# Audio tower on one core: half 0's first layer ahead of its gate, fewer filler products, and another way to the last sum

### Which function is being tuned?

```python
# x: (64, 125, 16); patches of 16 steps, stride 8 -> 14 per item, 896 tokens of D = 64
y = einsum(patches, W) + b                       # K = 256
h = layernorm(y) * gamma + beta
q, k, v = (layernorm(h) @ W_ for W_ in (Wq, Wk, Wv))   # 8 heads
attn = sigmoid(einsum("bifh,bjfh->bijh", q, k) * 8)
h = h + relu(einsum("bijh,bjfh->bifh", attn, v) @ Wo)
x = layernorm(h)
topk_vals, topk_idx = top_k(x @ gate_w + gate_b, 2)    # 16 experts
topk_w = softmax(topk_vals)
e = relu(x @ w1[e] + b1[e]) @ w2[e] + b2[e]            # every expert: 64 -> 128 -> 64
yf = x + sum(topk_w * e[topk_idx])
h = h + (yf - mean(yf)) / sqrt(var(yf) + eps) * gamma + beta
```

### Which lines change?

PE issues embeddings 2 and 3 behind the folding of the query weights; drops eleven fillers in the middle, and has one more at the start; runs half 0's `layer1(0)` before its gate logits; and moves the half 1 gate products. ACT and DVE are reordered to match. The third layer norm's sums come from ACT for even tiles and from DVE for odd ones. GpSimd adds `xs2` to `acc` in place of `collect_base`; the constant is written by DVE. The last `layer2` is made in two column halves, in two banks, and the final collecting goes through two tiles and then the other two; both end parts take their squares from ACT.

```diff
@@ gpsimd
-                if 0 < p < SUMMED[h]:
+                if p < SUMMED[h]:
                     pool.wait_ge(dve_part, k + 1)
-                    if p > 1:
+                    if p == 0:
+                        pool.wait_ge(act_xs2, h + 1)
+                        nc.gpsimd.tensor_tensor(acc[0:D, h, :], acc[0:D, h, :], xs2[0:D, h * N:(h + 1) * N],
+                                                ALU.add).then_inc(pool_acc, 1)
+                    else:
@@ scalar
+            def third_squares(h):
+                act.wait_ge(pe_hc, h + 1)
+                square_sums(2, tiles(h)[0::2], lambda t: attended(h, 0)[:, t % TH // 2, 0:D + 1])
...
             move_o(0)
+            third_squares(0)
             sigmoids(1)
             third_norm(0)
+            move_y(1, 0)
             move_xs2(0)
-            move_y(1, 0)
             act.wait_ge(ld_rows, 16)
             hidden(0)
             gate_shares(0)
             move_o(1)
+            third_squares(1)
             hidden(1)
             move_gT(0)
+            third_norm(1)
             hidden(2)
-            third_norm(1)
             move_xs2(1)
             hidden(3)
+            gate_shares(1)
             hidden(4)
-            gate_shares(1)
...
             final_squares(1)
+            final_squares(2)
@@ vector
             gates_start(1)
-            gates_end(1)
+            gates_pick(1)
             for k in range(LAST):
+                if k == LAST - 1:
+                    dve.wait_ge(act_z, 2 * LAST)
+                    for n in (1, 2):
+                        nc.vector.memset(summed(n)[:, :, D:], ROOT).then_inc(dve_roots, 1)
                 gated(k)
+                if k == 0:
+                    gates_end(1)
...
-            final_moments(2)
-            dve.wait_ge(act_sq, len(SQUARES))
-            final_scaled(1)
-            final_scaled(2)
+            for n in (1, 2):
+                dve.wait_ge(act_sq, SQUARES.index((3, FINAL[n])) + 1)
+                final_scaled(n)
             finish(1)
             finish(2)
@@ tensor
-            keep_warm(4, 7)
+            keep_warm(5, 7)
...
-            for i in range(len(GROUPS)):
-                embed(i)
+            embed(0)
+            mm(bank[SHIFT2_BANK][:, 0:D + 1], tokbe.broadcast_to([D, ROW]), centre_mean, start=True,
+               stop=True).then_inc(pe_shift2, 1)
+            embed(1)
             pe.wait_ge(ld_qk, 16)
             fold_weights(qk_w, FOLD_BANK[0], pe_fold_qk)
+            embed(2)
+            embed(3)
             pe.wait_ge(ld_vo, 16)
             pe.wait_ge(dve_shift, 1)
             pe.wait_ge(dve_shift2, 1)
             fold_weights(vo_w, FOLD_BANK[1], pe_fold_vo)
-            pe.wait_ge(dve_y, 1)
-            keep_warm(2, E_BANK[0])
             pe.wait_ge(ld_const, 16)
             pe.wait_ge(act_a, 1)
             features_first(0)
-            keep_warm(2, E_BANK[0])
             pe.wait_ge(dve_a, 1)
             features_first(1)
             pe.wait_ge(dve_y, 4)
-            keep_warm(1, E_BANK[0])
...
             residual_base(0)
+            residual(0)
             pe.wait_ge(act_t, 4)
             pe.wait_ge(dve_t, 4)
-            scores(1, range(0, TH // 2))
-            residual(0)
-            scores(1, range(TH // 2, TH))
-            keep_warm(2, O_BANK[0][0])
+            scores(1, range(TH))
             attend(1)
-            keep_warm(1, SPARE)
             features_first2(0)
+            pe.wait_ge(ld_w1, 16)
             pe.wait_ge(dve_h1b, 2)
-            keep_warm(2, Z_BANK[0][1])
+            layer1(0)
             pe.wait_ge(ld_gw, 16)
             gate_logits(0)
-            pe.wait_ge(ld_w1, 16)
-            layer1(0)
...
             layer2(1)
+            layer1(3)
             gate_logits(1)
-            layer1(3)
             layer2(2)
             layer1(4)
+            layer1(5)
             gates_first(1)
-            layer1(5)
...
-                    collect_base(0)
                     pe.wait_ge(pool_acc, pool_sums(EP - 1))
-                    collect(0, acc[:, 0, :]).then_inc(pe_fin, 1)
-            layer2(LAST)
-            for n in (1, 2):
-                collect_base(n)
+                    collect(0, acc[:, 0, :], first=True).then_inc(pe_fin, 1)
+            layer2_last(0)
+            layer2_last(1)
             pe.wait_ge(dve_part, LAST)
             for n in (1, 2):
-                collect(n, part[:, (LAST - 1) % 3, :])
-            pe.wait_ge(pool_acc, pool_sums(LAST))
-            for n in (1, 2):
+                pe.wait_ge(dve_roots, n)
+                collect(n, part[:, (LAST - 1) % 3, :], first=True)
+                pe.wait_ge(pool_acc, pool_sums(LAST))
                 collect(n, acc[:, 1, :])
-            for n in (1, 2):
                 pe.wait_ge(dve_last, n)
                 collect(n, part[:, LAST % 3, :]).then_inc(pe_fin, 1)
```

More of the change, by code:

```diff
@@ L95, in audio_tower @@
         dev3 = sb("dev3", [T, NT, D])
-        twice = sb("twice", [T, NT, 2 * D + 1])
+        twice = sb("twice", [T, NT, 2 * D])
         h1b = sb("h1b", [T, NT, D])
@@ L132, in audio_tower @@
          dve_xff, dve_t, dve_ysb, dve_oT, dve_h1b, dve_xn2, dve_gap, dve_gate, dve_lg, dve_part, dve_last, dve_var,
-         dve_fin, dve_out) = (
+         dve_fin, dve_out, dve_roots) = (
              sem(n) for n in (
@@ L136, in audio_tower @@
                  "dve_xd", "dve_a", "dve_m", "dve_xff", "dve_t", "dve_ysb", "dve_oT", "dve_h1b", "dve_xn2", "dve_gap",
-                 "dve_gate", "dve_lg", "dve_part", "dve_last", "dve_var", "dve_fin", "dve_out"))
+                 "dve_gate", "dve_lg", "dve_part", "dve_last", "dve_var", "dve_fin", "dve_out", "dve_roots"))
         pool_idle, pool_half, pool_rstd, pool_acc = (
@@ L152, in audio_tower @@
                  (3, FINAL[2])]
-        SQUARES = [(0, GROUPS[0]), (0, GROUPS[1]), (1, GROUPS[0]), (0, GROUPS[2]), (1, GROUPS[1]), (0, GROUPS[3]),
-                   (1, GROUPS[2]), (1, GROUPS[3]), (3, FINAL[1])]
-        MOMENTS = [(2, tiles(0)), (2, tiles(1)), (3, FINAL[0]), (3, FINAL[2])]
+        SQUARES = [(0, GROUPS[0]), (0, GROUPS[1]), (1, GROUPS[0]), (1, GROUPS[1]), (0, GROUPS[2]), (0, GROUPS[3]),
+                   (1, GROUPS[2]), (1, GROUPS[3]), (2, tiles(0)[0::2]), (2, tiles(1)[0::2]), (3, FINAL[1]),
+                   (3, FINAL[2])]
+        MOMENTS = [(2, tiles(0)[1::2]), (2, tiles(1)[1::2]), (3, FINAL[0])]
         def root_made(n, ts):
@@ L177, in audio_tower @@
         LAST = len(STEPS) - 1
+        LAST_BANK = (OUT_BANK[LAST % 3], SPARE)
         def pool_sums(k):
-            return sum(0 < p < SUMMED[h] for h, p in STEPS[:k + 1])
+            return sum(p < SUMMED[h] for h, p in STEPS[:k + 1])
         def embedded(g):
@@ L226, in inverse_root @@
             def inverse_root(n, ts):
[L227 to L230, removed]
+                for part_ts in ((ts[0::2], ts[1::2]) if n == 2 else (ts,)):
+                    if (n, part_ts) in SQUARES:
+                        pool.wait_ge(act_sq, SQUARES.index((n, part_ts)) + 1)
+                    else:
+                        pool.wait_ge(dve_var, MOMENTS.index((n, part_ts)) + 1)
                 r, at = slice(0, ROW if n < 2 else T), slice(ts[0], ts[-1] + 1)
@@ L236, in _ @@
             for k, (h, p) in enumerate(STEPS):
-                if 0 < p < SUMMED[h]:
+                if p < SUMMED[h]:
                     pool.wait_ge(dve_part, k + 1)
-                    if p > 1:
+                    if p == 0:
+                        pool.wait_ge(act_xs2, h + 1)
+                        nc.gpsimd.tensor_tensor(acc[0:D, h, :], acc[0:D, h, :], xs2[0:D, h * N:(h + 1) * N],
+                                                ALU.add).then_inc(pool_acc, 1)
+                    else:
                         pool.wait_ge(pool_acc, pool_sums(k - 1))
-                    nc.gpsimd.tensor_tensor(acc[:, h, :], acc[:, h, :], part[:, k % 3, :],
-                                            ALU.add).then_inc(pool_acc, 1)
+                        nc.gpsimd.tensor_tensor(acc[:, h, :], acc[:, h, :], part[:, k % 3, :],
+                                                ALU.add).then_inc(pool_acc, 1)
                 if h == 1 and p == 2:
@@ L278, in third_norm @@
                     last = nc.scalar.activation(
-                        twice[:, t, 0:2 * D].rearrange("p (i d) -> p i d", d=D),
+                        twice[:, t, :].rearrange("p (i d) -> p i d", d=D),
                         attended(h, 0)[:, t % TH // 2, 1:D + 1].unsqueeze(1).broadcast_to([T, 2, D]), ACT.Copy,
@@ L332, in _ @@
             nc.scalar.copy(wf[:, 1, :], bank[WF_BANK[1]][:, 0:WIDE]).then_inc(act_wf, 1)
-            act.wait_ge(ld_apart, 16)
-            nc.scalar.copy(apart_j[:, :], apart_raw[:, 0:128])
-            nc.scalar.copy(apart_i[:, :], apart_raw[:, 128:]).then_inc(act_apart, 1)
             first_squares(0)
             first_squares(1)
-            second_squares(0)
-            first_squares(2)
-            second_squares(1)
```

(83 more changed lines are left out.)

### Where does the old version spend its time?

The page is one execution under the profiler, slowest core; times in us unless marked ns, Lnnn a source line. Parts: engine busy times, 40 slices in busy tenths (PEclk is TensorE's granted clock), DMA queues, the critical chain, the costliest instruction groups (busy, mean ns, idle before and its releaser), DMA issues.

```text
span 78.4 us, 1741 instructions
## 1 busy us (share of the span) xinstructions
PE 67.3 (86%) x652; PEld 37.5 (48%) x652; DVE 38.5 (49%) x144; ACT 35.9 (46%) x102; POOL 23.9 (30%) x31
## 2 busy tenths in 40 slices
PE   5899999899799969999937980999999999999700
PEld 2199999446248735576303610433324462327700
DVE  0212268495274157966332443843633664976180
ACT  0620678383472143461755065259495609470200
POOL 2000157642000022000500000489755285565160
PEclk9999999999999999999999999999999999999999
DMA  0899930000000000000003679910589920020002
GB/s 0 175 357 341 414 142 0 0 0 8 0 0 8 4 8 0 0 4 0 0 15 84 193 218 212 217 26 15 167 231 260 229 54 0 0 59 0 0 0 59
DMA packets 4861, 6.86 MB, mean 87 GB/s; under 512 B 1491, under 2 KB 4211, under 8 KB 4854
## 3 DMA queue, kind: packets, MB, share of 16 engines
q1 hardware_dynamic: 4246, 6.02, 27.5%
q10 hardware_dynamic: 608, 0.74, 3.3%
HBM read 6.47 MB, written 0.29 MB: 86 GB/s over the span
## 4 chain that ended last, share of the span: by engine, by line
PE 80%; ACT 5%; DVE 4%; DMA 3%; POOL 2%; issue 2%; POOLq 1%; DVEq 0%; ACTq 0%
PE bank L730 18%; PE bank L739 17%; PE bank L626 7%; PE bank L647 5%; PE bank L686 4%; PE bank L749 3%; PE bank L617 3%; DMA norm<-in_norm_dram 3%; PE bank L634 2%; ACT h1e L328 2%; POOL rstd L232 2%; PE bank L714 2%; PE bank L661 2%; PE bank L694 2%; PE bank L744 2%
## 5 line engine op out<-in xcount | busy, mean ns | idle before, releaser
L328 ACT ACTIVATE h1e<-bank,rows 128x448 f32<-128x448 f32 x32 | 18.0, 633 | 16.3 <-PE bank L730 16.3
L232 POOL TENSOR_TENSOR rstd<-var,mhalf 128x2 f32<-128x2 f32 (+2 forms) x13 | 9.9, 770 | 33.6 <-DVE var L431 19.3
L241 POOL TENSOR_TENSOR acc<-acc,part 128x448 f32<-128x448 f32 x12 | 13.6, 1133 | 17.7 <-DVE part L509 16.8
L730 PE MATMUL bank<-xs,w_sb 64*128 64x448 f32 x64 | 15.3, 571 | 0.0
L739 PE MATMUL bank<-h1e,w_sb 128*64 128x448 f32 x64 | 14.1, 555 | 0.0
L509 DVE SCALAR_TENSOR_TENSOR part<-bank,rows,gbc 128x448 f32<-128x448 f32 (+1 forms) x15 | 9.6, 650 | 8.4 <-PE bank L739 7.5
L730 PEld LDWEIGHTS bank<-xs,w_sb 64*128 64x128 f32 x64 | 5.6, 185 | 6.4 <-ACT h1e L328 4.2
L739 PEld LDWEIGHTS bank<-h1e,w_sb 128*64 128x64 f32 x64 | 3.7, 135 | 8.4 <-ACT h1e L328 5.7
L617 PE MATMUL bank<-idle 128*128 128x512 bf16 x16 | 6.0, 458 | 0.9 <-POOL idle L222 0.9
L626 PE MATMUL bank<-wf,xT 128*128 128x130 f32 x32 | 5.8, 362 | 0.0
L626 PEld LDWEIGHTS bank<-wf,xT 128*128 128x128 f32 x32 | 5.6, 274 | 0.1
(11 more groups left out here) (93 smaller groups left out, 83.0 us busy)
## 6 DMA issues: line engine op xcount, KB each, us to landing
gbc<-gates_dram SPq DMA_DIRECT2D x4, 448.0 KB, 6.3
w_sb<-in_w_dram SPq DMA_DIRECT2D x2, 512.0 KB, 6.1
gbc<-gates_dram SPq DMA_DIRECT2D x8, 112.0 KB, 2.9
gbc<-gates_dram SPq DMA_DIRECT2D x4, 224.0 KB, 3.9
qk_w<-in_qk_dram ACTq DMA_DIRECT2D x1, 384.0 KB, 4.2
vo_w<-in_vo_dram SPq DMA_DIRECT2D x1, 384.0 KB, 5.4
xT<-in_x_dram SPq DMA_DIRECT2D x2, 132.0 KB, 3.5
xT<-in_x_dram SPq DMA_DIRECT2D x1, 260.0 KB, 5.2
```

Of the source, the lines that this page charges most:

```text
L232: nc.gpsimd.tensor_tensor(rstd[r, n, at], var[r, n, at], mhalf[r, at], ALU.pow).then_inc(pool_rstd, 1)
L241: nc.gpsimd.tensor_tensor(acc[:, h, :], acc[:, h, :], part[:, k % 3, :], ALU.add).then_inc(pool_acc, 1)
L328: nc.scalar.activation(h1e[:, k % 3, i, :], bank[Z_BANK[k % 2][i]][:, 0:N], ACT.Relu, bias=b12T[:, 2 * p + i:2 * p + i + 1]).then_inc(act_ ...
L730: mm(bank[Z_BANK[k % 2][i]][:, 0:N], w1_sb[r, p, :], xs2[r, h * N:(h + 1) * N], start=True, stop=True).then_inc(pe_z, 1)
```

### How long did it take before?

| what | value |
|---|---|
| device time, median | 80.79 us |
| profiled execution: its own time | 80.21 us |
| its span | 78.4 us |
| PE busy | 67.3 us (86%) |
| DVE, ACT, POOL busy | 38.5, 35.9, 23.9 us |
| share of PE in the chain that ended last | 80% |
| PE busy from 32 to 38 us, at a granted clock of 1.00 | 6.00 us |
| PE idle before the first product that needs `gc` (3.15 us) | 0.33 us |
| 16 filler products of zeros, busy | 6.0 us |
| 64 matmul records each of `layer1`, `layer2`, busy | 15.3, 14.1 us |

### Did it help?

Faster: a run takes 8.7% less time than it did.

| | before | changed |
|---|---|---|
| executions measured with the change | 80.60, 80.79, 80.83, 80.86 us | 73.66, 73.89, 77.55, 78.77 us |
| median of them | 80.81 us | 75.72 us |
| ratio of times | | 0.9134, 95% interval 0.9098 to 0.9170 |
| span of the profiled execution | 78.4 us | 71.6 us |

The change is a gain. The changed kernel's times fall into two groups, 73.7 to 73.9 and 77.6 to 78.8 us, and its median of 75.72 us lies in the gap between them, where none of the four fell; the ratio compares only executions within 1.5% of the quickest of each kernel. So the gain is 6.8 us between the two profiled executions (by their spans), and 3.8 us between these medians.

The account below looks back on a forecast made before the run. The prediction took the kernel as bound by TensorE, busy 86% of the span. Its terms, 3.1 + 0.9 + 0.6 + 1.1 = 5.7 us, less 0.2 us, gave 5.5 us: 75.3 us, between 73.0 and 77.4 us.

Parts of the forecast that it names:

- The two waits in the middle: TensorE's half 1 transposes wait 1.76 us for normalisation, its gate transposes 2.08 us; reordering saves 3.1 us, leaving 0.7 us.
- The residual on GpSimd: GpSimd takes over adding the residual to the result, in slack, from products that cost TensorE 0.63 us twice.
- The fillers of the front: In the front, two pairs of filler products go, 0.54 and 0.43 us, with the next work ready: 0.9 us.
- Statistics and residual(0): Attention output statistics split between ScalarE and VectorE, residual(0) ahead of half 1's scores: 0.6 us, an estimate.
- The end: Residual products (0.63 us twice) and the last root's 0.72 us wait: 1.1 us counted of 2.0 us.
- The fear that shorter collecting may expose GpSimd's last sum: At the collecting, TensorE's shorter work may expose GpSimd's last sum; hence only 1.1 of 2.0 us counted.
- The broadcast gates: The gates' broadcast transfers move forward less than TensorE does; 0.2 us taken back from the gain.
- The clock: TensorE's instruction rate doubles during the embeddings; an earlier doubling gives up to 1.7 us more, chance one in four.
- The feared clock in the middle: Without eleven fillers TensorE's clock falls; 6.0 us of work between 32 and 38 us doubles, ending at about 81.3 us.

### Why was the prediction right?

**The outcome.** Forecast were 75.3 us (73.0 to 77.4) and faster with a chance of 0.93; the median was 75.72 us and the ratio 0.913. The main cause is the new order in the middle, as forecast: made alone in the kernel before, it gave 75.7 to 77.2 us where that kernel took 80.4 us at the least, and the stretch from `project(1)` to `layer2(3)` fell from 16.66 to 12.90 us. The second cause, in the quick executions, is that TensorE's clock happened to rise earlier: 2.48 us. That the median came so near to the forecast is partly luck: the terms that were counted gave 4.3 us for 5.5 us, and the median lies between a group of executions at 73.7 to 73.9 us and one at 77.6 to 78.8 us.

**The two waits in the middle.** Forecast were 3.1 us, with 0.7 us of waiting left; the stretch with them became 2.93 us shorter in the changed kernel, with 1.27 us of waiting left. The waits themselves gave 2.57 us; 0.36 us that the forecast didn't have came from TensorE's own products, more of which now stand in a row. What was left of the wait above the forecast was the last step of half 1's gates on VectorE, which took 1.05 us instead of 0.23 us while GpSimd added the residual.

**The residual on GpSimd** (its sum of `xs2` into `acc`, in place of two products) was forecast to run in slack. This step was wrong. It takes 0.44 us off the collecting of half 0 (1.37 us before, 0.93 us after), and costs 0.83 us on the path in the middle: with only the middle's order changed in the kernel before, where GpSimd doesn't add the residual, VectorE's step took 0.23 us and the stretch was shorter by just that.

**The fillers of the front.** Forecast were 0.9 us for two pairs of fillers, TensorE's products of zeros. All eleven that were dropped are together worth 0.67 us (the changed kernel with them back took 33.36 us from the end of the weight folding to `layer2(3)`, without them 32.69 us). ScalarE took some of what TensorE gave up: the mask casts had moved behind the folding and stood in the chain with 0.17 and 0.47 us.

**The front's order** (embeddings, shift product and folding now alternate) had been taken as free, and wasn't: with the clock rising at 10.0 us in both, the folding ended at 14.36 instead of 13.72 us. With the old order put back into the changed kernel, the next stretch, up to half 1's queries, took 6.97 us for 6.55 us, so that 0.4 of the 0.64 us come back there.

**Statistics and residual(0).** Forecast were 0.6 us. From the folding's end to `project(1)` the changed kernel gained 1.06 us, of which 0.67 us are the fillers, so 0.39 us are left for splitting the sums of the third layer norm, for issuing `residual(0)` earlier and for the reordering together. No run separates them.

**The end.** Forecast were 1.1 us of 2.0, and 0.97 us came (0.44 us at half 0, 0.53 us behind it). The size was right and one of its parts wrong: the last root at GpSimd had not waited 0.72 us behind the other. That is its own duration; its input was ready at 74.91 us and it began at about 74.98 us. It takes 0.70 us after the change as well, and ahead of it GpSimd now waits 0.47 us for ScalarE's squares. At half 0 the gain is that of the two products of `collect_base`, which had taken 0.63 us; the 0.53 us at the end are the sum of several edits (the other two products, the last `layer2` in column halves, the squares on ScalarE) that no run separates. The fear that shorter collecting may expose GpSimd's last sum came true in part: in the quick profile it ended at 65.35 us, when TensorE's product ahead of it ended at 65.34 us, but in an execution of 79.13 us TensorE waited 0.44 us for it.

**The broadcast gates.** 0.2 us were set aside, since their transfers move forward less than TensorE does. The mechanism was right and the price depends on the execution. Half 1's gates are now written to DRAM while half 0's broadcast is still under way, and that write took 4.29 us in the quick profile for 1.55 us before. There TensorE never waited for it. With only the middle's order changed the write took 5.27 us, and 0.24 us were lost again: that kernel ended 3.0 us earlier, where its middle had gained 3.76 us and a rise of the clock 1.1 us later had cost 0.52 us. In a second profile of the unchanged new kernel it took 5.58 us and cost 0.6 us, and with the old front order put back 6.25 us, with 1.7 us of waiting at TensorE. Why the transfers take so differently long stays open.

**The clock.** An earlier rise of TensorE's clock, worth up to 1.7 us, was given one chance in four, on the strength of a fifth filler at the start. It was a real term, and too small: in the profiled execution the rise came at 4.05 us for 10.0 us, which is worth 2.48 us. That it came there was luck and isn't the filler's doing alone: with that filler alone added, the kernel before took 80.46 us at best, against 80.38 us without it, and in another execution of the changed kernel, of 79.13 us, the clock rose only at 15.0 us, which cost 4.8 us against the quick one. Without the clock the terms sum to 6.8 − 2.48 = 4.3 us, where 5.5 us had been forecast. An execution with a rise at 15.0 us thus lies outside the forecast on the slow side (over 77.4 us), as five of ten did; of the other four of these five it isn't known when the clock rose.

**The feared clock in the middle** didn't fall in the changed kernel, though its fillers are gone: the granted clock is full in the middle of both its profiles, and its mean was 0.965 or more in all ten executions. The kernel before, with fillers, had mean granted clocks of 0.90 to 0.96 in 6 of 18 executions whose clock is on record; in the one profile that caught such a fall (83.44 us, that kernel with one more filler) it stood behind the two long waits. The fear isn't refuted for every order, though: with the old front order put back and no fillers in the middle, three of seven executions had means of 0.91 to 0.93 and took 79.3 to 82.4 us, and no profile shows where.

What stays open: what decides when the clock rises, and whether five fillers make a rise at 4 us possible. Three of 25 executions with five fillers ended as the one profiled with that rise (73.66, 73.88, 73.89 us, all of the changed kernel), and none of those with four is known to have; with such numbers that isn't settled. Also open is why the kernel with the fillers back spread to 82.43 us at a mean granted clock of 0.992.

### What carries over to other kernels?

Look for an instruction on a side engine that stands behind a large one in its list while the bound engine waits for it: two moves of this kind, with one product put ahead of the wait, gave 3 of the 4.3 us that the code brought. Before "spare" work goes to GpSimd, see what VectorE does at that moment: a short step there can take on the whole length of GpSimd's. Before a result that goes by way of DRAM is made earlier, see which transfers it will then meet: half 1's gates were written 6.9 us earlier in the span, and their broadcast began only 4.1 us earlier. And before a reordering is judged by 1 or 2 us in a kernel of 80 us, measure one kernel several times and compare stretches in which one and the same instruction takes equally long, since the clock of the first 15 us alone moved the end by nearly 5 us.

### What did the runs show of the hardware?

- The moment at which TensorE goes from 1.2 to 2.4 GHz differs from execution to execution of one kernel after the same, unbroken work: 4.05 and 15.0 us here, and 9.1 to 15.3 us in the other profiles. The Trainium skill (TensorE: Matmul & The Clock Gate, "What's actually happening" in Part 1) says that the same kernel turns at different places, by where its start falls for the monitor, and puts the variation at half a microsecond either way. The traces agree that the place differs, but here it differs by up to 11 us; whether the start decides it, no run here shows. The cost of the rise at 15.0 us was 4.8 us of 77.
- The granted clock can fall well inside a kernel, and did so behind long waits: behind stretches with TensorE busy 2.25 of 3.0 us and 1.21 of 3.3 us the granted clock was 0.53 and 0.50. The kernel before did not always pay this: in its own profile TensorE was busy about as much there (2.28 of 3.0 us, 2.10 of 3.3 us), and the clock stayed at 1.00.
- VectorE's sum of two operands from SBUF took 1.05 us instead of 0.23 us while GpSimd summed two others, and ended 0.08 us behind it. The Trainium skill (SBUF — State Buffer, "Who interferes with whom") says that a VectorE instruction with two SBUF inputs contends with a GpSimd instruction that reads SBUF, and that the loser blocks for the whole instruction; the trace agrees. A gated product, with one of its two large inputs in PSUM, kept its 0.68 us (at 63.24 us) under GpSimd's sum of 62.92 us.
- A small write (half 1's gates, 28 KB to DRAM) landed 1.55 us behind its issue in the kernel before, where all transfers together moved 4 GB/s in the half microsecond behind it. It took 4.05 to 6.25 us in the six profiles in which half 0's broadcast was under way, with some 180 to 240 GB/s moving just behind its issue.
